# Two-layer decoder: weight quantising spread over the last chain's steps, row moves in two transfers, key stores interleaved, routing beside cross-attention

## The diff under test

The 24 pieces of 256 weight columns are summed in steps 8 to 31 of the last pass and rounded and clipped in steps 37 to 60, each behind the step's own work on VectorE; ScalarE takes the rounding constant off and writes the 16-bit weights. The rows of a chunk are moved by two transfers instead of eight. In the first pass the key stores are issued two behind each of two row loads, instead of four behind the second. The router's weights are laid out on all partitions; for seven batches GpSimd multiplies the rows with them, within the next batch's cross-attention, and VectorE sums the products. Ranks are worked out in three groups (batches 0 to 3, 4 and 5, 6 and 7), with running totals; the first two groups, twelve of the sixteen scatters, go within cross-attention.

```diff
+        GROUPS = ((0, 4), (4, 6), (6, 8))
+        RANKS = {("ranks", 0): 6, ("ranks", 1): 7}
...
+        W_PIECES = 3 * (NS // 2)
+        W_SUM, W_MEAN, W_ROUND = 8, 36, 37
+        def weight_piece(n):
+            a, c = n // (NS // 2), n % (NS // 2) * W8
+            whole = (wg_q, wu_q, wd_q)[a][:, :, :].rearrange("p k n -> p (k n)")
+            return w_raw[:, a, c:c + W8], whole[:, c:c + W8], wrec[:, a:a + 1]
...
             def move_x2(c):
                 sp.wait_ge(x2_ready, c + 1)
-                for j in range(4):
-                    for b2 in range(2):
-                        sp.dma_start(x_tok[(c % 2) * TC:(c % 2 + 1) * TC, (2 * j + b2) * 2 + c // 2, :],
-                                     x2c[b2 * TC:(b2 + 1) * TC, c % 2, j, :]).then_inc(x2_moved[c % 2], 16)
+                for b2 in range(2):
+                    sp.dma_start(x_tok.rearrange("p (j q) d -> p q j d", q=4)[(c % 2) * TC:(c % 2 + 1) * TC, 2 * b2 + c // 2],
+                                 x2c[b2 * TC:(b2 + 1) * TC, c % 2]).then_inc(x2_moved[c % 2], 16)
...
                     def load_rows(i, values=False):
                         for u in range(2):
                             sp.wait_ge(hc_ready, 4 * (NS * s + 2 * i + u) + 1)
                             sp.dma_start(bc[:, u], src[bass.ds(2 * i + u, 1)].broadcast_to([P, 2, CC]))\
                               .then_inc(bc_loaded[u], 16)
+                            if s == 0 and i:
+                                for g in range(4 * i + 2 * u - 5, 4 * i + 2 * u - 3):
+                                    if g >= 0:
+                                        store_keys(g)
                             if values:
...
-                        for g in range(4 * (i - 1), 4 * i):
-                            store_keys(g)
...
+                sp.dma_start(wr_dram[e].rearrange("k p -> p k"), w_r[:, :, e], allow_slow_non_contiguous=True).then_inc(r_wrow, 16)
...
+            sp.dma_start(r_w.rearrange("p e d -> p (e d)"),
+                         wr_dram.rearrange("e k p -> (e k p)").rearrange("(o n) -> o n", o=1).broadcast_to([P, NE * D])).then_inc(r_wrow, 16)
...
+                        if s == NCH and 0 <= j - W_ROUND - 2 < W_PIECES:
+                            weights_out(j - W_ROUND - 2)
...
+                def weights_out(n):
+                    src, dst, _ = weight_piece(n)
+                    act.wait_ge(w_clipped, n + 1)
+                    if n == 0:
+                        act.wait_ge(dve_set, 1)
+                    act.activation(dst, src, ACT.Identity, bias=n_magic[:, :]).then_inc(w_ready, 1)
...
-            for b in range(0, B, 2):
-                act.wait_ge(lg_xT[0], b // 2 + 1)
-                act.activation(w["xT"][:, 0].rearrange("p k c -> p (k c)"), banks[4][:, :], ACT.Copy).then_inc(lg_seen[0], 1)
+            act.wait_ge(lg_xT, 1)
...
+                def weights(j):
+                    n = j - W_SUM
+                    if 0 <= n < W_PIECES:
+                        if n == 0:
+                            dve.wait_ge(in_b1, 16 * 3)
+                        own.did(dve.tensor_reduce(wpart[:, n // (NS // 2), n % (NS // 2):n % (NS // 2) + 1], weight_piece(n)[0],
+                                                  AX.X, ALU.add, apply_absolute_value=True))
+                    if n == W_PIECES:
+                        own.wait()
+                        own.did(dve.tensor_reduce(wsum[:, :], wpart[:, :, :], AX.X, ALU.add))
+                        own.wait()
+                        dve.sem_inc(w_summed, 1)
+                    if j == W_MEAN:
+                        dve.wait_ge(w_totals, 1)
+                        link(dve.tensor_scalar(wmean[:, :], ybank[0][:, 0:3], 1.0 / (D * F), TINY, ALU.mult, ALU.max))
+                        link(dve.reciprocal(wrec[:, :], wmean[:, :]))
+                    n = j - W_ROUND
+                    if 0 <= n < W_PIECES:
+                        src, _, scale = weight_piece(n)
+                        link(dve.tensor_scalar(src, src, scale, MAGIC, ALU.mult, ALU.add))
+                        dve.tensor_scalar(src, src, MAGIC + 1.0, MAGIC - 1.0, ALU.min, ALU.max).then_inc(w_clipped, 1)
...
-                        if s == NCH and u < 3:
-                            own.did(dve.tensor_reduce(wpart[:, u, bass.ds(i, 1)], w_raw[:, u, bass.ds(W8 * i, W8)], AX.X, ALU.add,
-                                                      apply_absolute_value=True))
...
+                        if s == NCH:
+                            weights(j)
...
-                    own.did(dve.tensor_reduce(wsum[:, :], wpart[:, :, :], AX.X, ALU.add))
-                    own.wait()
-                    dve.sem_inc(w_summed, 1)
...
-            dve.wait_ge(b_full[4], 1)
-            own.did(dve.tensor_scalar(wmean[:, :], banks[4][:, 0:3], 1.0 / (D * F), TINY, ALU.mult, ALU.max))
-            own.wait()
-            dve.sem_inc(b_free[4], 1)
-            link(dve.reciprocal(wrec[:, :], wmean[:, :]))
-            for a, q in enumerate((wg_q, wu_q, wd_q)):
-                qf = q[:, :, :].rearrange("p k n -> p (k n)")
-                link(dve.tensor_scalar(w_raw[:, a, :], w_raw[:, a, :], wrec[:, a:a + 1], MAGIC, ALU.mult, ALU.add))
-                link(dve.tensor_scalar(w_raw[:, a, :], w_raw[:, a, :], MAGIC, 1.0, ALU.subtract, ALU.min))
-                link(dve.tensor_scalar(qf, w_raw[:, a, :], -1.0, None, ALU.max))
-            dve.sem_inc(w_ready, 1)
...
+            def route_setup():
+                own.did(dve.tensor_scalar(r_tri[:, :], causal[:, :], 0.0, None, ALU.is_lt))
+                own.did(dve.memset(r_oneb[:, :], 1.0))
+                own.did(dve.memset(r_run[:, :], 0.0))
+                for e in range(NE):
+                    own.did(dve.memset(r_base[:, e:e + 1], float(e * T)))
+                for q in range(BLKS):
+                    own.did(dve.memset(r_quo[:, :, q:q + 1], float(q * S)))
+                own.wait()
+            def logit_sums(b, h):
+                dve.wait_ge(r_mul, 2 * b.index + h + 1)
+                own.did(dve.tensor_reduce(r_lg[:, 2 * b.index + h, :], r_xw[:, h], AX.X, ALU.add))
+                own.wait()
+                dve.sem_inc(r_sum, 1)
+            def choose(g):
+                i0, i1 = 2 * GROUPS[g][0], 2 * GROUPS[g][1]
+                n = i1 - i0
+                lg, mx = r_lg[:, i0:i1, :], r_mx[:, :, i0:i1]
+                wide = lambda ap: ap.rearrange("p (i o) -> p i o", o=1).broadcast_to([P, n, NE])
+                link(dve.tensor_reduce(mx[:, 0, :], lg, AX.X, ALU.max))
+                link(dve.tensor_tensor(lg, lg, wide(mx[:, 0, :]), ALU.is_ge))
+                link(dve.tensor_tensor(lg, lg, prio[:, 0:1, :].broadcast_to([P, n, NE]), ALU.mult))
+                link(dve.tensor_reduce(mx[:, 1, :], lg, AX.X, ALU.max))
+                own.did(dve.tensor_tensor(r_oh[:, i0:i1, :], lg, wide(mx[:, 1, :]), ALU.is_ge))
+                own.wait()
+                dve.sem_inc(m_oh, 1)
+            def positions(g, freed):
+                i0, i1 = 2 * GROUPS[g][0], 2 * GROUPS[g][1]
+                n = i1 - i0
+                tot, inc, past, pre, rank = (r_tot[:, j, :, 0:n] for j in range(5))
+                turned = lambda ap: ap.rearrange("p (i e) -> p e i", e=NE)
+                own.did(dve.tensor_copy(pre, turned(banks[7][:, 0:n * NE])))
+                own.did(dve.tensor_copy(tot, turned(banks[7][:, n * NE:2 * n * NE])))
+                own.wait()
+                if freed:
+                    dve.sem_inc(b_free[7], 1)
+                for e in range(NE):
+                    own.did(dve.tensor_tensor_scan(inc[:, e], ones[:, 0:n], tot[:, e], 0.0, ALU.mult, ALU.add))
+                own.did(dve.tensor_tensor(pre, pre, tot, ALU.subtract))
+                own.wait()
+                wide = lambda ap: ap.rearrange("p (e o) -> p e o", o=1).broadcast_to([P, NE, n])
+                own.did(dve.tensor_tensor(past, inc, wide(r_run[:, :]), ALU.add))
+                own.did(dve.tensor_tensor(pre, pre, wide(r_base[:, :]), ALU.add))
+                own.wait()
+                own.did(dve.tensor_copy(r_run[:, :], past[:, :, n - 1]))
+                link(dve.tensor_tensor(rank, past, pre, ALU.add))
+                link(dve.tensor_tensor(rank, rank, r_oh[:, i0:i1, :].rearrange("p i e -> p e i"), ALU.mult))
+                link(dve.tensor_reduce(r_posf[:, i0:i1], rank.rearrange("p e i -> p i e"), AX.X, ALU.add))
+                own.did(dve.tensor_copy(pos_u[:, i0:i1], r_posf[:, i0:i1]))
+                own.wait()
+                dve.sem_inc(m_pos, 1)
...
+                            dve.sem_inc(r_xout, 1)
+                    if first and (when, p) == ("early", 7):
+                        route_setup()
+                    if b.index >= 2 and when == "early" and p in (1, 2):
+                        logit_sums(b.near(-2), p - 1)
+                    if (when, p, b.index) == ("early", 5, 5):
+                        choose(0)
+                    if (when, p, b.index) == ("mid", 0, 6):
```

(204 more changed lines are left out.)

15 lines of the change are left out of this document (6 added, 9 removed).

## The program it belongs to

```python
# layer 0: selective scan, then a gated chain over the tokens
def step(carry, xs):
    r = decay * r + kt * vt
    inp = (qt * r) @ Wi.T + bi
    gate = sigmoid(inp @ Wg.T + bg)
    blended = gate * state + (1.0 - gate) * inp
    state = tanh(blended @ A.T + inp @ Bm.T)
    out = state @ Wo.T + bo
# layer 0 feed-forward: ternary weights (three of 256 x 1024), int8 rows
scale = 1.0 / clip(mean(abs(w)), 1e-05)
wq = clip(round(w * scale), -1.0, 1.0) / scale
# layer 1: causal attention, cross-attention (16 heads, inner 1024), then
logits = x @ W_router                    # 4 experts
expert_idx = argmax(logits, axis=-1)     # one expert a token
h = gelu(einsum('th,ehi->tei', x, W1) + b1)
intermediate = einsum('te,tei->ti', one_hot(expert_idx, 4), h)
y = layer_norm(intermediate @ Wo + bo + x)
```

## The kernel as it stood

| what | value |
|---|---|
| time, median of 3 runs (range) | 1996.61 us (1983.57 to 1998.08) |
| the profiled execution: its own time, span | 1998.57 us, 1996.8 us |
| busy, share of the span: PE, DVE, ACT, POOL | 85%, 73%, 47%, 18% |
| last chain: a step with a magnitude sum, without one | 1.36 us, 1.18 us |
| granted TensorE clock, 1075 to 1400 us (self-attention) | 0.84 |
| granted TensorE clock, 1480 to 1720 us (cross-attention) | 1.00 |

### Profiler output for the unedited kernel

How to read it: one execution, slowest core, us unless ns; L and a number is a source line. 1 busy time by engine, 2 the same in 40 slices (tenths; PEclk the granted TensorE clock), 3 DMA queues, 4 the chain that set the end, 5 groups by cost and what they waited for, 6 DMA issues and landing times. The chain is left out here.

```text
span 1996.8 us, 37392 instructions
## 1 busy us (share of the span) xinstructions
PE 1703.0 (85%) x13103; PEld 1091.0 (55%) x13103; DVE 1461.2 (73%) x4098; ACT 944.0 (47%) x3204; POOL 362.7 (18%) x301
## 2 busy tenths in 40 slices
PE   6998899989999788597565899998699999966995
PEld 2333466636664444365233566565466676655884
DVE  5888799779986999445795787877577767721776
ACT  3554366525653455121575556555366656612221
POOL 0553055405550455000000000000000000012111
PEclk9999999988999899755786788888799999967998
DMA  5343133222321121200950000000011111004330
GB/s 221 99 124 115 45 94 112 73 56 76 112 86 28 50 65 44 71 6 13 215 139 1 1 1 1 1 1 1 1 64 43 60 48 43 1 21 133 99 116 9
DMA packets 79370, 124.28 MB, mean 62 GB/s; under 512 B 17806, under 2 KB 49935, under 8 KB 75600
## 3 DMA queue, kind: packets, MB, share of 16 engines
q1 hardware_dynamic: 77360, 117.68, 20.4%
q0 software_dynamic: 1824, 4.21, 0.6%
HBM read 89.31 MB, written 31.24 MB: 60 GB/s over the span
## 5 line engine op out<-in xcount | busy, mean ns | idle before, releaser
L1789 POOL TENSOR_TENSOR scan_out<-scan_out,bc 128x512 f32<-128x512 f32 x256 | 324.7, 1269 | 469.5 <-DVE gs L1260 368.3
L1305 DVE TENSOR_TENSOR_SCAN scan_out<-gbank,dbx 128x512 f32<-128x512 f32 x256 | 313.2, 1224 | 18.6 <-ACT dbx L765 1.3
L1927 PE MATMUL ybank<-scan_out,ident 128*128 128x512 f32 x512 | 292.7, 654 | 31.2 <-POOL scan_out L1789 30.6
L1888 PE MATMUL cbank<-gs,a_part 128*128 128x8 f16 x5120 | 173.1, 167 | 24.6 <-DVE gs L1292 22.4
L1264 DVE TENSOR_TENSOR dbx<-um,bc 128x504 f32<-128x504 f32 x256 | 171.0, 668 | 11.0 <-ACT dbx L765 10.9
L761 ACT ACTIVATE gbank<-ee,a_coef 128x504 f32<-128x504 f32 x256 | 173.5, 678 | 8.4 <-DVE scan_out L1305 2.4
L1888 PEld LDWEIGHTS cbank<-gs,a_part 128*128 128x128 bf16 x5120 | 151.5, 98 | 31.7 <-DVE gs L1292 23.2
L1808 POOL DMA_INDIRECT xs_dram<-x_row,pos_u x16 | 15.7, 980 | 839.9 <-DVEq L1726 835.4
L795 ACT ACTIVATE s_cur<-cbank 128x16 f32<-128x16 f32 x256 | 46.8, 183 | 231.3 <-PE cbank L1888 231.3
L1927 PEld LDWEIGHTS ybank<-scan_out,ident 128*128 128x128 f32 x512 | 78.2, 191 | 113.2 <-POOL scan_out L1789 99.6
L1881 PEld LDWEIGHTS cbank<-pparts,identb 128*128 128x128 bf16 x768 | 53.2, 103 | 146.1 <-ACT v_stage L779 76.7
(11 more groups left out here) (288 smaller groups left out, 3554.4 us busy)
## 6 DMA issues: line engine op xcount, KB each, us to landing
bc<-bcd SPq DMA_DIRECT2D x64, 512.0 KB, 4.9
w<-in_w SPq DMA_DIRECT2D x11, 1024.0 KB, 5.0
xs_dram<-no_row SPq DMA_DIRECT2D x1, 8995.0 KB, 59.8
kT_dram<-x_row SPq DMA_DIRECT2D x32, 256.0 KB, 5.5
v_dram<-v_stage SPq DMA_DIRECT2D x32, 256.0 KB, 4.7
x_kT<-kT_dram SPq DMA_DIRECT2D x8, 1024.0 KB, 4.8
x_v<-v_dram SPq DMA_DIRECT2D x8, 1024.0 KB, 4.8
v_ctx<-in_ctxT SPq DMA_DIRECT2D x32, 128.0 KB, 4.8
```

Source lines behind the costliest of these rows:

```text
L1305: dve.tensor_tensor_scan(hh[:, u % 2].rearrange("p b t -> p (b t)"), gbank[u % 2][:, :], dbx[:, u % 2].rearrange("p b t -> p (b t)"), 0.0, ...
L1789: pool.tensor_tensor(hc[:, u % 2, :], hh[:, u % 2].rearrange("p b t -> p (b t)"), bc[:, u // 4, 1, :], ALU.mult).then_inc(hc_ready, 1)
L1888: ins = pe.matmul(cbank[u % 2][:, m * B:(m + 1) * B], a_parts[a][:, k, m * P:(m + 1) * P], gs2[:, g, k * B:(k + 1) * B], start=False, stop ...
L1927: pe.matmul(ybank[u % 4][:, :], ident[:, :], hc[:, u % 2, :], start=False, stop=True, skip_group_check=True).then_inc(hc_used, 1)
```

## Forecast, written ahead of the run

The prediction took four stretches to change one after another, so their gains add up: 10 + 4 + 9 + 32 - 6 = 49 us, so 1948 us, with a range of 1928 to 1970 us.

## Measured

Run time went down by 1.5%.

The changed kernel takes 1960.90 us (median of 4 runs, 1960.27 to 1970.78); the kernel before, beside it, 1997.34 us (4 runs, 1983.57 to 2000.16). The ratio is 0.9849, with a 95% interval of 0.9810 to 0.9888. The profiled execution took 1961.21 us, with a span of 1959.3 us against 1996.8 us: 37.5 us less.

The account below looks back on a forecast made before the run.

Parts of the forecast that it names:

- Cross-attention's charge: Cross-attention: VectorE's added reductions, choices and ranks, about 28 us, mostly hide beside TensorE; 6 us charged as cost.
- Key stores between the row loads: First chunk: most of the key copy's 12.0 us of waits for its buffer's store should go, gaining 10 us.
- Sums behind the gate difference: Last chain: reductions fit VectorE's idle 0.7 us behind the gate difference, gaining 24 x 0.18 = 4 us.
- Rounding out of the way behind the chain: After the last chain: without quantising, the feed-forward waits only for two row moves, some 3 us, gaining 9 us.
- Router: From cross-attention's end to the first transposed expert block: 19 us should remain, gaining 32 us.
- The way to the other side: Cross-attention loses full clock, falling to 0.84: costs 59 us, kernel ends at 2007 us; chance of slower 0.01.

Follow-up runs that it names:

- the first half of the change alone: Kernel before plus key stores between row loads, row moves in two transfers, weights rounded in the last chain's steps, router as before: 1963.19 us, ratio 0.9872.

## Afterwards

### Why the prediction was right in its direction, near in its size by luck, and wrong in two of its steps

The forecast was 1948 us, within 1928 to 1970 us; 1960.9 us was measured. It came out near by luck: cross-attention cost 26.0 us more than forecast, and against that stood 10.5 us from a wait that the forecast did not see and 12.6 us in self-attention that are not shown to be the change's doing. Without the 12.6 us the time would have been some 1974 us, an estimate from the two traces, and outside the range.

**The main cause of the outcome.** The kernel is faster because the feed-forward starts 32.0 us earlier: 10.0 us from the key stores, 10.5 us from a wait for the weights, 4.0 us from the sums and 7.6 us from the rounding. Taking the router out of its place behind cross-attention gained another 30.2 us there, and all of it was given back within cross-attention, which grew by 32.0 us, from 336.9 to 368.9 us. With the first half of the change alone, the router as before, the kernel took 1963.2 us, as much as with all of it, and cross-attention and router together 386.4 us against 389.3 us.

**Cross-attention's charge, 6 us: wrong.** The forecast counted 28 us of added VectorE work, and let most of it hide because VectorE was busy for 31 of 40 us. That part held: with GpSimd's products cut to one column, VectorE's busy time in the stage was 22.6 us above the kernel before's, and the stage 5.8 us longer. What the forecast put at nothing is GpSimd's products, which hold up the scalings and scans of VectorE's that meet them. A product of 128x1024 took 2.34 us (median), and the twelve scalings of 128x256 that met one took 1.85 to 2.43 us instead of 0.35 us and ended 0.15 us behind the product. The scalings' busy time grew from 73.0 to 95.0 us, and four small scans from 0.4 to 4.3 us; together 26 us. With the products cut to one column the scalings were back at 73.3 us, cross-attention took 26.2 us less (342.7 us), and the kernel 1936.2 us. Of the 32.0 us, the products are thus 26.2 us: TensorE idle for 20.0 us longer, and busy for 6.0 us longer at a lower mean clock. The other 5.8 us remain when they are gone, with the sums (3.9 us less when they were cut, in a pair of traces), the choices and the ranks among them.

The Trainium skill says on its page "SBUF — State Buffer", section "Who interferes with whom", of VectorE's two-port modes and GpSimd: "Whoever issues first gets the shared pair for the whole instruction; the other fully blocks (not throttle)." The trace agrees as to the blocking: the longest scaling, 2.43 us, is about a product's length, 2.34 us, and not twice its own 0.35 us. In which mode the scalings ran no run here shows.

**A wait that the forecast did not see: 10.5 us gained.** In the kernel before, VectorE waited for the three weight transfers before the last pass's first step, and the whole chain stood still for 10.6 us. The change moved that wait to the ninth step, whose sum starts at 840.7 us, as the last of the weights land; the first step came at 849.91 us before and at 829.45 us after, of which 10.0 us had been gained earlier. With the wait put back, the chain stood still for 9.9 us again, and the feed-forward started 8.4 us later than with the whole change. The forecast read the steps' own length and not what ended the wait before the first of them.

**The other terms.** Key stores between the row loads: forecast 10 us, and the last load of the scan's rows came at 768.2 us instead of 778.2 us. Sums behind the gate difference: forecast 4 us, and from the chain's first step to its last tanh it took 75.7 us instead of 79.7 us; steps with two roundings took 1.18 us like the others, but for three of 1.25 to 1.28 us where they begin. Rounding out of the way behind the chain: forecast 9 us, measured 7.6 us (from the last tanh to the feed-forward's start, 24.9 to 17.3 us), because the two row moves took 4.7 us from the first's issue to the rows' use and not 3 us. Router: forecast 32 us, measured 30.2 us.

**The way to the other side.** The forecast's counter-case, a fall of cross-attention's clock to 0.84, did not come: the stage's mean went from 0.99 to 0.96, TensorE was busy for 9.1 us longer with nearly the same matmuls, and with the products cut the clock was 0.98. In a window of 40 us in which the clock was 1.00 before and after, TensorE was busy for 36.3 us instead of some 38.7 us: it waited for VectorE.

**What stays open.** Self-attention, unchanged, took 290.3 us before and 277.7 us after, and this 12.6 us is part of the measured difference; the other stretches of the two traces sum to 24.9 us. It is not shown to be the change's doing: in the kernel with cut sums, whose program is the same as the changed one's up to cross-attention, the stage took 286.5 us; with the first half of the change alone, 289.8 us; in the kernel before, traced twice more, 290.2 and 287.1 us. Of the 12.6 us, 11.8 us is TensorE's busy time, 267.0 against 255.2 us for the same matmuls, at a mean granted clock of 0.85 against 0.90; what sets that clock was not found. The gain against other runs of the kernel before is smaller, too: seven of them had a median of 1981.4 us, 20.5 us above the changed kernel's 1960.9 us. The feed-forward took 149.6 to 152.2 us in the five traces of kernels with the first half of the change and 147.6 to 147.8 us in the three of the kernel before; which part of the change lengthens it was not tested.

### What to carry to other kernels

Work put on an idle engine is not free if it holds up what the busy engine needs: beside another engine's softmax, look at the length of each VectorE instruction that overlaps a GpSimd one, and not at busy shares. Where a stage starts with a wait for a transfer that only its later steps need, the row of its first instruction shows it, and moving the wait can be worth as much as moving work (here 10.5 us, against 4.0 us for the sums and 7.6 us for the rounding). When work is taken from behind a stage into it, compare the two stretches together.

### What the runs showed of the hardware that was not expected

- VectorE's sums over 128x1024, 1.21 us each, fourteen of them, cost 3.9 us by one pair of traces in a stage in which TensorE is busy for 88% of the time; GpSimd's products of the same size cost 26.2 us.
- A product on GpSimd held up twelve scalings of 128x256 and two scans of 128x4 to its end, but not the five reciprocals of 128x4 that began within one (0.18 us each) or two small copies out of TensorE's result banks (0.17 us).
- The twelve scatters that GpSimd issued within cross-attention, 1.27 us apart, are no part of that loss beyond the 5.8 us that remain without the products.
- An unchanged stage in which TensorE is busy for over 90% of the time, self-attention, took from 277.6 to 290.3 us in eight traces, and by windows of 90 to 100 us of it the granted clock was 0.89 to 0.91 in the changed kernel's trace (277.7 us) and 0.83 to 0.88 in that of the kernel before (290.3 us).
